# A state-space mixer with routed feed-forward: the mixing part in another order on every engine

### Which function is being tuned?

```python
mod = (_silu(L0_c) @ L0_wmod).reshape(L0_c.shape[0], 6, 1, -1)
sa, ca, ga, sb, cb, gb = (mod[:, 0], mod[:, 1], mod[:, 2], mod[:, 3], mod[:, 4], mod[:, 5])
ga = (2 * (ga >= 0) - 1) * jnp.maximum(jnp.abs(ga), 0.25)
gb = (2 * (gb >= 0) - 1) * jnp.maximum(jnp.abs(gb), 0.25)
h = _layernorm(x, axis=-1) * (1 + ca) + sa
x = x + ga * _L0_attn_ref(h, ...)
h = _layernorm(x, axis=-1) * (1 + cb) + sb
x = x + gb * _L0_ffn_ref(h, ...)
```

### What was edited?

All engines run the same mixing work in another order, with some waits changed to fit.
- ScalarE's order is written out: batch 1's normalization, modulation and last tap are taken among batch 0's steps; the placing of a batch is called in pieces, with the logarithm, modulation and the guess of the norm between them; the copies of rows 3, 4 and 5 come at other points.
- TensorE takes `delta_product(1)` behind batch 0's output, and `delta_product(b + 2)` at the end of iteration b. Rows 3 and 4 are made behind batch 0's output, row 5 in iteration 2. `transposes1` is split in two. Some banks and weight buffers are exchanged.
- The clamps of the gates run on VectorE on rows of 4x512; for ga it was GpSimd on the row and VectorE on the columns, for gb GpSimd. The clamp of gb, and the transfer of its result, are in the feed-forward part. The diagonal scales (Dga) are made by one instruction where there were four.
- VectorE takes batch 1's row statistics within batch 0's first convolution tap, and batch 3's ahead of batch 0's margin products.

```diff
-        wm = [at(f"wm{n}", [P, KT, 512], F32, o) for n, o in enumerate((o_raw, o_raw + ZB, o_whi, o_whi + ZB, o_xs + ZB, o_xs + 2 * ZB))]
+        wm = [at(f"wm{n}", [P, KT, 512], F32, o) for n, o in enumerate((o_raw, o_raw + ZB, o_xs + 2 * ZB, o_whi + ZB, o_xs + ZB, o_whi))]
...
-        row_bank = (pO[0], pX, pO[0], pO[0], pT[0], pT[1])
-        col_bank = (pO[1], pO[1], pO[1], pO[1], pT[0])
+        row_bank = (pO[0], pX, pO[0], pT[0], pT[1], pO[1])
+        col_bank = (pO[1], pO[1], pO[1], pT[0], pT[1])
...
-            def gate(r, ready):
-                pool.wait_ge(s_rw[r], 1)
-                g = mod_row[r % 2]
-                step.mark(pool.tensor_scalar(signs[:, :], g[:, :], 0.0, None, ALU.is_ge))
-                step.link(pool.tensor_scalar(gate_row[:, :], g[:, :], 0.25, None, ALU.max))
-                step.mark(pool.tensor_tensor(gate_row[:, :], gate_row[:, :], signs[:, :], ALU.mult))
-                step.link(pool.tensor_scalar(wd_row[:, :], g[:, :], -0.25, None, ALU.min))
-                step.link(pool.tensor_scalar(signs[:, :], signs[:, :], -1.0, 1.0, ALU.mult, ALU.add))
-                step.link(pool.tensor_tensor(wd_row[:, :], wd_row[:, :], signs[:, :], ALU.mult))
-                pool.tensor_tensor(gate_row[:, :], gate_row[:, :], wd_row[:, :], ALU.add).then_inc(ready, 1)
...
-            gate(2, s_gar)
-            pool.wait_ge(s_rw[3], 1)
-            pool.tensor_scalar(cb1[:, :], mod_row[1][:, :], 1.0, None, ALU.add).then_inc(s_cb1, 1)
-            pool.wait_ge(s_gas, 16)
-            pool.wait_ge(s_gar, 1)
-            pool.wait_ge(s_wds, 16)
-            gate(5, s_gbr)
...
             def mod_row_copy(r):
                 act.wait_ge(s_mm, r + 1)
-                if r >= 2:
+                if r in (2, 3):
                     act.wait_ge(s_mc, r - 1)
                 if r == 4:
                     act.wait_ge(s_gar, 1)
                 if r == 5:
-                    act.wait_ge(s_cb1, 1)
-                act.activation(mod_row[r % 2][:, :], row_bank[r][0:NB, :], ACT.Copy).then_inc(s_rw[r], 1)
+                    act.wait_ge(s_mc, 4)
+                    act.wait_ge(s_wdr, 1)
+                act.activation(mod_row[r % 2][:, :], row_bank[r][0:NB, :], ACT.Identity,
+                               bias=1.0 if r in (0, 3) else 0.0).then_inc(s_rw[r], 1)
...
+            def place(b, js=range(TJ)):
                 act.wait_ge(s_off, b + 1)
-                if b == 0:
+                if b == 0 and 0 in js:
                     act.wait_ge(s_wg, NB)
-                    act.wait_ge(s_mm, 6)
-                    act.wait_ge(s_cols, 5)
+                    act.wait_ge(s_mm, 5)
+                    act.wait_ge(s_cols, 4)
                     act.wait_ge(s_wds, 16)
                     act.wait_ge(s_sms, 2)
-                    act.wait_ge(s_gbr, 1)
-                for j in range(TJ):
+                for j in js:
...
-            modulate_and_tap(0)
+            modulate1(0, (0, 1))
+            last_tap(0, (0, 1))
+            modulate1(0, (2, 3))
+            last_tap(0, (2, 3))
             exp_minus_abs(0)
+            log_part(0)
             mod_row_copy(2)
-            log_part(0)
             guess1(1)
             normalize1(1)
+            modulate1(1, (0, 1))
             act.wait_ge(s_An, 1)
             decay(0)
+            last_tap(1, (0, 1))
             act.wait_ge(s_const, 9)
-            act.wait_ge(s_Dga, KT)
+            act.wait_ge(s_Dga, 1)
             diagonals(0)
+            modulate1(1, (2, 3))
+            last_tap(1, (2, 3))
+            guess1(2)
+            exp_minus_abs(1)
+            diagonals(1)
+            log_part(1)
+            normalize1(2)
             mod_row_copy(3)
-            modulate_and_tap(1)
-            guess1(2)
-            for b in range(NB):
-                if b + 1 < NB:
-                    exp_minus_abs(b + 1)
-                    diagonals(b + 1)
-                    log_part(b + 1)
-                if b < 2:
-                    normalize1(b + 2)
-                if b == 0:
-                    mod_row_copy(4)
-                    mod_row_copy(5)
-                if b == 2:
-                    split_first(range(4))
-                if b > 0:
-                    place(b - 1)
-                if b + 1 < NB:
-                    decay(b + 1)
-                guess2(b)
-                if b < 2:
-                    modulate1(b + 2, range(KT))
-                normalize2(b)
-                margin_exp(b)
-                if b < 2:
-                    last_tap(b + 2, range(KT))
-                if b == 0:
-                    guess1(3)
+            mod_row_copy(4)
+            decay(1)
+            guess2(0)
+            modulate1(2, (0, 1))
+            guess1(3)
+            modulate1(2, (2, 3))
+            last_tap(2, range(KT))
+            normalize2(0)
+            margin_exp(0)
+            normalize1(3)
+            exp_minus_abs(2)
+            diagonals(2)
+            place(0, (0,))
+            log_part(2)
+            place(0, (1,))
+            modulate1(3, (0, 1))
+            place(0, (2, 3))
+            decay(2)
+            modulate1(3, (2, 3))
+            guess2(1)
+            last_tap(3, range(KT))
+            normalize2(1)
+            margin_exp(1)
+            exp_minus_abs(3)
+            diagonals(3)
+            place(1, (0,))
+            log_part(3)
+            place(1, (1, 2, 3))
+            decay(3)
+            mod_row_copy(5)
+            guess2(2)
+            normalize2(2)
+            margin_exp(2)
+            split_first(range(4))
+            place(2, (0, 1, 2))
+            guess2(3)
+            place(2, (3,))
+            normalize2(3)
+            margin_exp(3)
...
             def mod_rows(r):
                 pe.wait_ge(s_wm[r], 16)
-                if r in (2, 3):
-                    pe.wait_ge(s_rw[2 * r - 4], 1)
-                if r == 4:
+                if r == 2:
+                    pe.wait_ge(s_rw[0], 1)
+                if r in (3, 4):
                     pe.wait_ge(s_hT, KT * 2)
+                if r == 5:
+                    pe.wait_ge(s_x2, TJ * 2 + 1)
...
+                if r == 2:
+                    pe.wait_ge(s_gar, 1)
...
             def transposes1(b, ks=range(KT)):
                 for k in ks:
-                    if k < 2:
-                        wait(pe, s_e0, KT * TJ * (b - 2))
-                    if b == 2 and k == 0:
-                        pe.wait_ge(s_cols, 5)
-                        pe.wait_ge(s_rw[5], 1)
+                    wait(pe, s_e0, KT * (TJ * (b - 3) + k + 1))
+                    if b == 2 and k < 2:
+                        pe.wait_ge(s_cols, 3 + k)
...
-                wait(pe, s_x2, TJ * b)
+                wait(pe, s_x2, TJ * (b - 1) + ORDER.index(3) + 1)
...
-                    pe.wait_ge(s_hT, KT * min(b + 3, NB))
+                    pe.wait_ge(s_hT, min(KT * (b + 2) + j + 3, KT * NB))
+                else:
+                    pe.wait_ge(s_hT, min(KT * (b + 3) + j - 1, KT * NB))
...
             delta_product(0)
             mod_rows(2)
             C_product(0)
+            B_product(0)
+            transposes1(1, (0, 1))
             turn(2)
-            B_product(0)
             state_product(0)
-            mod_rows(3)
-            transposes1(1)
-            turn(3)
+            transposes1(1, (2, 3))
             for b in range(NB):
                 nxt = b + 1 < NB
-                if nxt:
-                    delta_product(b + 1)
-                for j in ORDER:
+                for j in ORDER[:3]:
                     skip_product(b, j)
+                if b == 0:
+                    skip_product(b, 0)
                 pe.wait_ge(s_hm, b + 1)
                 pe.wait_ge(s_wg, b + 1)
-                for j in ORDER:
+                for j in ORDER[:3]:
                     state_output(b, j)
+                if b > 0:
+                    skip_product(b, 0)
+                state_output(b, 0)
                 if b == 0:
+                    delta_product(1)
+                    mod_rows(3)
                     mod_rows(4)
+                    turn(3)
+                else:
+                    permuted_block(b - 1, 0)
+                    permuted_block(b - 1, 1)
                 if nxt:
                     C_product(b + 1)
                 if b == 0:
-                    mod_rows(5)
-                if b > 0:
-                    permuted_block(b - 1, 0)
-                    permuted_block(b - 1, 1)
+                    turn(4)
+                if b == 1:
+                    transposes1(b + 2, (0, 1))
                 if nxt:
                     B_product(b + 1)
                 if b == 0:
-                    turn(4)
+                    transposes1(b + 2, (0, 1))
+                if b == 2:
+                    mod_rows(5)
                 if b > 0:
                     permuted_block(b - 1, 2)
                     permuted_block(b - 1, 3)
-                if b + 2 < NB:
-                    transposes1(b + 2)
```

(125 more changed lines are left out.)

3 lines of the change are left out of this document (removed).

### What did one profiled run look like?

How to read it: one execution, slowest core, us unless ns; L and a number is a source line. 1 busy time by engine, 2 the same in 40 slices (tenths; PEclk the granted TensorE clock), 3 DMA queues, 4 the chain that set the end, 5 groups by cost and what they waited for, 6 DMA issues and landing times.

```text
span 588.2 us, 7668 instructions
## 1 busy us (share of the span) xinstructions
PE 520.1 (88%) x2280; PEld 394.5 (67%) x2280; DVE 349.9 (59%) x724; ACT 265.9 (45%) x524; POOL 165.4 (28%) x176
## 2 busy tenths in 40 slices
PE   7887969799733999999999999999999999999970
PEld 1325335464512779888888888888888988978850
DVE  4687769969766866445454554536444554646680
ACT  2608336775466765344344345235334434532320
POOL 1151063012210333024006005103303303534883
PEclk9997979989775799999999999999999999999995
DMA  8914012122030204002102202202201200143895
GB/s 307 409 64 145 9 48 98 72 72 73 6 139 1 75 3 145 1 2 91 55 1 73 74 1 73 74 1 72 75 1 45 100 2 1 25 121 109 146 123 73
DMA packets 15008, 44.19 MB, mean 75 GB/s; under 512 B 5016, under 2 KB 5016, under 8 KB 11624
## 3 DMA queue, kind: packets, MB, share of 16 engines
q1 hardware_dynamic: 10600, 34.71, 16.6%
q0 software_dynamic: 4352, 8.69, 8.2%
HBM read 34.94 MB, written 8.71 MB: 74 GB/s over the span
## 4 chain that ended last, share of the span: by engine, by line
PE 79%; DVE 7%; ACT 7%; issue 3%; DMA 1%; POOL 1%; ACTq 1%; DVEq 0%; SPq 0%; POOLq 0%
PE bank L1038 31%; PE bank L1012 31%; PE bank L916 3%; ACT XSfull L709 3%; PE bank L875 3%; PE bank L881 2%; PE bank L920 2%; PE bank L841 2%; ACT XSfull L713 1%; DVE st L1106 1%; DMA x_in<-x 1%; PE bank L868 1%; ACT z L618 1%; POOL out L577 1%; DVE xc L1138 1%
## 5 line engine op out<-in xcount | busy, mean ns | idle before, releaser
L531 POOL TENSOR_TENSOR Wlo<-raw,Whi x56 | 70.7, 1298 | 241.8 <-ACT Whi L802 241.8
L1012 PE MATMUL bank<-XShi,Whi 128*128 x320 | 115.3, 360 | 9.5 <-ACT XShi L778 9.5
L1439 DVE TENSOR_TENSOR acc<-acc,bank 128x512 f32<-128x512 f32 x119 | 81.0, 688 | 66.7 <-PE bank L1038 61.2
L1012 PE MATMUL bank<-XSlo,Whi 128*128 x320 | 115.2, 360 | 0.0
L1012 PE MATMUL bank<-XShi,Wlo 128*128 x320 | 115.1, 360 | 0.0
L1038 PE MATMUL bank<-Whi,ahi 128*128 128x512 f32 x272 | 106.3, 391 | 2.6 <-DVE alo L1429 2.6
L1423 DVE TENSOR_TENSOR twice_h<-twice_h,bank 128x512 f32<-128x512 f32 (+2 forms) x80 | 48.4, 608 | 99.6 <-ACT twice_h L787 97.8
L1038 PE MATMUL bank<-Wlo,ahi 128*128 128x512 f32 x272 | 106.1, 390 | 0.0
L1038 PE MATMUL bank<-Whi,alo 128*128 128x512 f32 x272 | 106.0, 390 | 0.0
L796 ACT ACTIVATE ahi<-twice_h 128x512 fp32r<-128x512 f32 (+2 forms) x80 | 45.6, 570 | 125.2 <-PE bank L1038 117.5
L787 ACT ACTIVATE twice_h<-bank 128x512 f32<-128x512 f32 (+2 forms) x80 | 42.5, 531 | 88.5 <-PE bank L1012 77.8
(11 more groups left out here) (171 smaller groups left out, 569.3 us busy)
## 6 DMA issues: line engine op xcount, KB each, us to landing
raw<-wffn SPq DMA_DIRECT2D x16, 1024.0 KB, 5.2
wm<-wmod SPq DMA_DIRECT2D x6, 1024.0 KB, 12.6
out<-res SPq DMA_DIRECT2D x4, 1024.0 KB, 4.4
x_in<-x SPq DMA_DIRECT2D x3, 1024.0 KB, 12.6
ga_bc<-ga_rows SPq DMA_DIRECT2D x4, 256.0 KB, 3.4
x<-x SPq DMA_DIRECT2D x1, 1024.0 KB, 6.4
bc<-router_rows_scaled SPq DMA_DIRECT2D x4, 256.0 KB, 3.6
wx_sb<-wx SPq DMA_DIRECT2D x1, 514.0 KB, 8.6
```

What stands on the lines that cost most here:

```text
L531: pool.tensor_tensor(Wlo[:, hb % 2, c, :], raw[:, c, :], Whi[:, hb % 2, c, :].bitcast(F32), ALU.subtract).then_inc(s_wlo, 1)
L1012: mm = pe.matmul(hP[(par + u) % 2][m][:, c0:c1], W[wp][:, par, 2 * e + k // 2, o:o + P], XS[xp][:, k, bass.ds(start_row[u] + c0, c1 - c0)] ...
L1439: dve.tensor_tensor(acc[:, n, :], acc[:, n, :], yP[s][:, :], ALU.add).then_inc(s_yu, 1)
```

### How long did it take before?

| | |
|---|---|
| time, median of 3 | 589.61 us (588.86 to 589.65) |
| profiled execution, own time | 589.94 us |
| its span | 588.2 us |
| busy: PE, DVE, ACT, POOL | 520.1, 349.9, 265.9, 165.4 us |
| mean granted TensorE clock | 0.944 |
| PE busy in 60 to 90 us, granted clock | 24.83 us, 0.89 |
| PE busy in 90 to 120 us, granted clock | 24.24 us, 0.93 |
| PE busy in 120 to 150 us, granted clock | 28.18 us, 0.96 |
| PE busy in 150 to 180 us, granted clock | 14.93 us, 0.72 |
| PE busy in 180 to 210 us, granted clock | 19.82 us, 0.71 |
| PE busy in 230 to 400 us, granted clock | 170.00 us, 1.00 |

### What was expected?

The prediction took the mixing part as bound by a loop of three engines and by what stands too early in a queue. Gains of about 9, 6 to 7, 2.4 and 1 to 2 us, less costs, gave 17 to 18: 572 us (564 to 583).

### Faster or slower?

Change in run time: -3.5%.

The changed kernel takes 567.68 us (median of 4, 567.50 to 568.13), the kernel before 589.45 us in the same comparison. The ratio is 0.9646 (95% interval 0.9629 to 0.9663): faster by 3.5%, 20.9 us by the ratio (the two medians are 21.8 us apart). The prediction was 572 us, between 564 and 583 us.

A forecast was written before the change was run, and what follows sets the result against it.

The forecast's parts named there:

- the gain lies in the mixing part, and nothing in the feed-forward part: Whole kernel: nothing in TensorE's closing feed-forward stage gets shorter; what counts is how early the fourth batch's routing is done.
- 1.5 us for a later normalization: Cost set against the gains: about 1.5 us for a later normalization of batch 3.
- up to 1 us for the clamp of gb: Cost set against the gains: up to 1 us for the clamp in the feed-forward stage.
- batch 1's delta product stood too early, ahead of batch 0's skip products: Batch 0's iteration, TensorE's queue: this product (4.74 us) is taken ahead of batch 0's skip products; the change sets it behind.
- About 9 us in batch 0's iteration: Batch 0's iteration: about 9 us net gain, with most of VectorE's 8.15 us and the scan's 2.35 us of waiting gone.
- VectorE's 8.15 us wait for the router row: Batch 0's iteration: VectorE stands still 8.15 us until the turned router row arrives; turning it earlier should remove most.
- the scan's 2.35 us wait for the decay: Batch 0's iteration: the scan waits 2.35 us for the decay, behind batch 1's normalization on ScalarE; most should go.
- The clamp of ga as a cost of four row operations on VectorE: Batch 0's iteration: the gate clamp moves to VectorE's path with four row operations, counted within the 9 us net.
- 6 to 7 us for the delta products at the head of the next two iterations: Iterations after batch 0's: 3.54 us delta products on the chain move ahead of the prefix, where TensorE waits: 6 to 7 us.
- 2.4 us for the last block: Last iteration: the fourth block of placing, some 2.4 us, goes behind the guess of the norm.
- 1 to 2 us for placing in pieces: Placing in pieces lets the logarithm and modulation pass it: 1 to 2 us gained.
- The row of gb's gate sent to a later iteration: Batch 0's iteration, TensorE: the last gate's modulation row (3.60 us), between C and B, goes to a later iteration.

### Why the total was right and several of its steps were not

The main cause of the 20.9 us is the order of work up to the second prefix count, where the profile is 20.1 us shorter: less work now stands in one engine's queue ahead of what another engine waits for.

Up to the first prefix the profile is 14.0 us shorter, or 15.0 us counted from the start of batch 0's C product. Batch 1's normalization and transposes now come early enough not to hold up batch 0's output on TensorE, and VectorE no longer works beside GpSimd's clamp of ga. With these two parts put back the first prefix came 10.1 us later by that count, and the kernel took 576.23 us, 8.9 us more. The 4.9 us that remain are about what the earlier turn of the router row gave when it alone was moved in the kernel before (5.2 us up to the first prefix; 585.13 us, 3.5 us of the time).

From the first to the second prefix the gain is 6.1 us. The next delta product now fills TensorE's wait for VectorE ahead of the prefix, and batch 3's transposes no longer wait for a whole batch's placing on ScalarE. With these two parts put back this stage took 36.85 us instead of 26.61, and the kernel took 583.87 us, 15.7 us more.

The 15.7 and 8.9 us sum to 24.6 us, more than the whole gain; their intervals reach some 2 and 3 us to either side. A part of the excess shows in the trace. With the delta products and the placing put back, the stage takes 36.85 us, where the kernel before needed 32.70, because another part of the change put batch 3's modulation ahead of ScalarE's guess of the norm: the modulation waits 4.04 us for transposes, the guess comes 34.6 us behind the first prefix instead of 25.4, and TensorE waits 3.22 us for the margins. So that order needs the other two parts to be harmless. This is read from the traces; no run moved the guess alone.

- **That the gain lies in the mixing part, and nothing in the feed-forward part**: right. The mixing part is 21.1 us shorter (first feed-forward product at 171.25 us, before 192.39), the rest 1.1 us. The two costs that were set against it, 1.5 us for a later normalization and up to 1 us for the clamp of gb, do not show: the stage from the last prefix to the feed-forward part grew by 0.14 us, and the feed-forward part, where gb is now clamped, did not grow.
- **That batch 1's delta product stood too early, ahead of batch 0's skip products**: wrong. With all delta products put back at the head, the first prefix comes 50.2 us behind batch 0's C product, as in the changed kernel. Moved to the later places alone in the kernel before, the delta products made it slower by 3.2 us: batch 1's then pushed the router row 3.4 us further behind batch 0's output, and batch 2's stood ahead of the first prefix and held it up by 2.0 us. That TensorE was busy with the product early did not say that anything behind it was late for it.
- **About 9 us in batch 0's iteration, most of it VectorE's 8.15 us wait for the router row and the scan's 2.35 us wait for the decay**: the stage up to the first prefix gained 14.0 us. The 8.15 us were a real price but mis-sized: with the router row turned earlier in the kernel before, and nothing else, the wait fell to 1.84 us, the first prefix came 5.2 us earlier and the kernel took 585.13 us, 3.5 us less. Batch 1's start was priced at the 2.35 us that the scan waited. Put back alone it moves the first prefix by 8.6 us and the kernel to 576.92 us, 9.9 us more, since batch 1's transposes stand on TensorE ahead of batch 0's output and wait there for ScalarE.
- **The clamp of ga as a cost of four row operations on VectorE**: wrong in sign. Put back on GpSimd, it brings the first prefix 4.9 us later and the kernel to 570.11 us, 2.9 us more (the intervals of the two ratios just overlap). On GpSimd it took from 27.77 to 38.50 us in the kernel before, and four of VectorE's convolution taps beside it took 5.10 us; on VectorE it takes 2.2 us, with no wait ahead of it, and four taps take 2.73.
- **6 to 7 us for the delta products at the head of the next two iterations, as TensorE waits ahead of the prefix anyway**: right in the size, but only beside the rest of the change. In the kernel before TensorE waited 1.23 us ahead of the first prefix and not at all ahead of the second, so there was little to fill. In the changed order, with the delta products put back at the head, it waited 4.10 and 4.16 us there and then ran each product in 5.62 and 5.38 us for 3.60; this cost 5.0 and 3.4 us in the two stages and 6.7 us of the time.
- **2.4 us for the last block and 1 to 2 us for placing in pieces**: mis-sized. Each batch placed in one piece, with batch 3's transposes behind its permuted blocks, costs 6.4 us. The last iteration held 1.5 of it; the first to second stage held 5.5, because batch 3's transposes waited 3.68 us for ScalarE.
- **The row of gb's gate sent to a later iteration**: its new place was not priced. There it stands between B and the permuted blocks that ScalarE waits for, on the chain with 3.52 us, in the stage from the second to the third prefix, the only one that became clearly longer (28.18 to 29.43 us). No run moved this row alone.

That the sum came near was in part luck. By the stages, batch 0's iteration was put at 9 us and gained 14.0; the next two were put at 7 to 9 us and gained 4.8; the last was put at 2.4 us and gained 2.5; and costs of some 2.5 us did not show. The errors had both signs.

### What carries over to other kernels?

In a loop where several engines run ahead of each other, the price of an instruction early in one queue is what the other engines wait for behind it, not its own duration; the same move can gain 6.7 us in one order and lose 3.2 us in another. So take the parts of a reordering away one at a time from the finished kernel, and some in pairs, and compare stage by stage; a part that is tried alone on the old order can come out with the other sign, as the delta products did. And ask of every instruction that is moved out of one stage what it stands in front of in the next.

### What did the runs show of the hardware?

VectorE's work was held up beside GpSimd's tensor-tensor operations. In the kernel before, a convolution tap of 0.75 us took 1.75 us while GpSimd multiplied two rows, and an operation on 128x16 numbers took 1.25 us (another of the clamp's took 0.17) next to a GpSimd operation of 1.27 us. With the clamp of ga on GpSimd, four taps took 4.13 and 4.02 us instead of 2.73, each group beside a tensor-tensor operation (1.27 and 1.59 us). The Trainium skill says of VectorE and GpSimd (page "SBUF — State Buffer", section "Who interferes with whom"): "only the shared port pair causes contention, and it's an exclusive lock." The trace agrees for tensor-tensor operations on GpSimd: an operation that started soon after one took 1.0 to 1.1 us longer, most of that operation's time. Beside GpSimd's tensor-scalar operations of 1.06 to 1.92 us a tap took at most 1.10 us, so these held it up by 0.35 us only.

TensorE's waits cost a second time. Behind a wait of 4.10 us the delta product took 5.62 us at a granted clock of 0.64, so partly at the lower of the two levels, and 3.60 us where the products before it had kept TensorE busy. Behind 3.28 us of waiting for the gate row the state products took 6.54 us at a granted clock of 0.55, for 3.67. From 30 to 120 us the granted clock is 1.00 in the changed kernel and was 0.89 to 0.93 in the kernel before. The Trainium skill says that the throttled state is the default, and that activity releases it (page "TensorE: Matmul & The Clock Gate", section "What's actually happening"); the trace agrees.
